# Company multiplied with its indices as TensorE's stationary operand, and movie's row sums closed block by block

### Which function is being tuned?

```python
def _norm_rows(emb, s):
    mask = s != 0
    safe = jnp.where(mask, s, jnp.ones_like(s))
    return jnp.where(mask[:, None], emb / safe[:, None], emb)
...
decades = d @ W_dec
decades = _norm_rows(decades, jnp.sum(d, axis=1))
movies = m @ W_mov
decades = _norm_rows(decades, jnp.sum(m, axis=1))
categories = _norm_rows(c @ W_cat, jnp.sum(c, axis=1))
persons = _norm_rows(p @ W_per, jnp.sum(p, axis=1))
companies = _norm_rows(q @ W_com, jnp.sum(q, axis=1))
return jnp.concatenate([decades, movies, categories, persons, companies], axis=1)
```

### What was edited?

Company's matmuls swap operands: 64 columns of indices become the stationary operand and the 64 weight columns move, so that the product has the batch on its partitions, and its row sums are four columns. Movie's "late" block goes away: its last adds go to the three running blocks, each of which is summed by quarter into the same four columns when the last add to it is done, the last of them ahead of the last unit's embedding. The narrow accumulator takes direct sums only. The last movie pieces are cut as 7, 5, 4+3, 3+2+2, 2+1+1 chunks in place of 6, 6, 4+3, 2+2+2+1, 1+1+1+1.

```diff
-             for slot in (((3, 3),), ((3, 1, -2),), ((3, -1), (3,)), ((1, -1), (2,), (1, -1), (1,)),
-                          ((1,), (1,), (1,), (1,)))]
+             for slot in (((3, 3, -1),), ((3, 2),), ((3, -1), (3,)), ((2, -1), (2,), (2,)), ((2,), (1,), (1,)))]
...
-N_LATE = 6
+N_LATE = 9
...
-            ADDS.append((_i, "late" if _i >= LATE_FROM else _p.chunks[_c], _c, _n))
+            ADDS.append((_i, _p.chunks[_c], _c, _n))
...
+LAST_NARROW = max(d for d in DIRECT if d[0] < LATE_FROM)
...
-SUM_AFTER = {"person": piece_units("person"), "company": piece_units("company"), "movie": UNITS_TO[LATE_FROM - 1]}
-PACK_BEFORE = FIRST_UNIT[LATE_FROM + 1]
+def adds_until_block(b):
+    return max(k + 1 for k, (i, name, c, n) in enumerate(ADDS) if name == "movie" and n > b)
...
+SUM_AFTER = {"person": piece_units("person"), "company": piece_units("company")}
+NARROW_UNTIL = UNITS_TO[LATE_FROM - 1]
+PACK_BEFORE = FIRST_UNIT[LATE_FROM + 2]
 CONVERT_AFTER = UNITS_TO[LATE_FROM + 2]
+CLOSE_AFTER = {UNITS_TO[LATE_FROM + 3]: 2, UNITS_TO[LATE_FROM + 6]: 1}
...
-        sum_ps = {name: psum(f"sum_ps_{name}", HALF) for name in ("person", "company")}
+        sum_ps = {"person": psum("sum_ps_person", HALF), "company": psum("sum_ps_company", QUARTERS)}
+        company_emb_ps = emb_ps["company"].rearrange("p (j f) -> p j f", j=QUARTERS)
...
-                    act.wait_ge(narrow_summed, 1)
+                    act.wait_ge(products, NARROW_UNTIL)
...
+            def finish_company():
+                dve.wait_ge(row_sums, 3)
+                invert(sum_ps["company"])
+                nc.vector.tensor_tensor(result["company"][:].rearrange("p (j f) -> p j f", j=QUARTERS), company_emb_ps,
+                                        by_factor(inverse[:, 0:QUARTERS]), ALU.mult).then_inc(finished["company"], 1)
...
+            def embed_by_quarter(ps, w, idx, opens=False, closes=False):
+                for j in range(QUARTERS):
+                    for h in range(0, P, FACTORS):
+                        last = nc.tensor.matmul(ps[h:h + FACTORS, j, :], idx[:, j * P + h:j * P + h + FACTORS], w,
+                                                start=opens and j == 0, stop=closes, skip_group_check=True)
+                return last
...
+                if name == "company":
+                    return embed_by_quarter(company_emb_ps, w, idx, opens=start, closes=stop)
...
+                if name == "company":
+                    return sum_by_quarter(sum_ps[name], idx, column[:, 0:1], opens=start, closes=stop)
...
+                    if u + 1 == len(UNITS):
+                        pe.wait_ge(summed, adds_until_block(0))
+                        sum_movie_by_quarter(block_of("movie", 0), closes=True).then_inc(row_sums, 1)
                     for b in range(n):
                         name = PIECES[i].chunks[c + b]
                         last = embed(name, weights(i, c + b), idx[:, b * BATCH:(b + 1) * BATCH],
...
-                if u + 1 == SUM_AFTER["movie"]:
-                    pe.wait_ge(summed, adds_until("movie"))
-                    for b in range(BLOCKS):
-                        last = sum_narrow(ones, block_of("movie", b), stop=(b == BLOCKS - 1))
-                    last.then_inc(narrow_summed, 1)
+                if u + 1 in CLOSE_AFTER:
+                    b = CLOSE_AFTER[u + 1]
+                    pe.wait_ge(summed, adds_until_block(b))
+                    sum_movie_by_quarter(block_of("movie", b))
...
-            pe.wait_ge(summed, adds_until("late"))
-            sum_by_quarter(movie_sum_ps, running["late"][:], ones[:, 0:1], closes=True).then_inc(row_sums, 1)
```

More of the change, by code:

```diff
@@ L132, in piece_units @@
     return UNITS_TO[max(i for i, p in enumerate(PIECES) if name in p.chunks)]
-SUM_AFTER = {"person": piece_units("person"), "company": piece_units("company"), "movie": UNITS_TO[LATE_FROM - 1]}
-PACK_BEFORE = FIRST_UNIT[LATE_FROM + 1]
+def adds_until_block(b):
[3 more added lines that the diff above has]
+PACK_BEFORE = FIRST_UNIT[LATE_FROM + 2]
 CONVERT_AFTER = UNITS_TO[LATE_FROM + 2]
+CLOSE_AFTER = {UNITS_TO[LATE_FROM + 3]: 2, UNITS_TO[LATE_FROM + 6]: 1}
+assert adds_until_block(2) <= ADDS_TO[LATE_FROM + 2] and adds_until_block(1) <= ADDS_TO[LATE_FROM + 6]
 FINISH_AFTER = {"category": 6, "person": adds_until("person") + 3, "company": adds_until("company") + 3}
@@ L158, in build @@
         running = {name: sb(f"running_{name}", [P, BLOCKS * BATCH]) for name in BIG}
-        running["late"] = sb("running_late", [P, BATCH])
         ones = sb("ones", [P, FACTORS])
@@ L189, in build @@
         summed = sem("summed")
-        narrow_summed = sem("narrow_summed")
         packed_copied = sem("packed_copied")
@@ L252, in _ @@
             nc.gpsimd.memset(decade_rows[0:A_DECADE, :], 0.0).then_inc(masks_set, 1)
-            for name in ("company", "movie", "late"):
+            for name in ("company", "movie"):
                 nc.gpsimd.memset(running[name][:], 0.0).then_inc(cleared, 1)
@@ L293, in invert @@
                 then(nc.vector.reciprocal(inverse[:, 0:columns], divisor[:, 0:columns]))
+            def finish_company():
[3 more added lines that the diff above has]
+                                        by_factor(inverse[:, 0:QUARTERS]), ALU.mult).then_inc(finished["company"], 1)
+                dve.wait_ge(finished["company"], 1)
             def finish(name, n):
@@ L311, in _ @@
                 else:
-                    if name in ("company", "movie", "late"):
-                        dve.wait_ge(cleared, 1 + ("company", "movie", "late").index(name))
+                    if name in ("company", "movie"):
+                        dve.wait_ge(cleared, 1 + ("company", "movie").index(name))
                     dve.wait_ge(summed, k)
@@ L324, in _ @@
                 if k + 1 == FINISH_AFTER["company"]:
-                    finish("company", 3)
+                    finish_company()
             dve.wait_ge(row_sums, 4)
@@ L385, in multiply_c, with sum_movie_by_quarter @@
                 return sum_narrow(ones[0:C_ROWS, :], idx)
+            def sum_movie_by_quarter(idx, closes=False):
+                opens = "movie by quarter" not in opened
+                opened.add("movie by quarter")
+                return sum_by_quarter(movie_sum_ps, idx, ones[:, 0:1], opens=opens, closes=closes)
             def block_of(name, b):
@@ L415, in _ @@
                             if i >= LATE_FROM:
-                                last = sum_by_quarter(movie_sum_ps, rows, ones[:, 0:1], opens=True)
+                                last = sum_movie_by_quarter(rows)
                             elif name == "movie":
-                                last = sum_narrow(ones, rows)
+                                last = sum_narrow(ones, rows, stop=(i, c + b) == LAST_NARROW)
                             else:
@@ L488 @@
     blocks = [b.reshape(2, FACTORS, HALF).transpose(0, 2, 1).reshape(BATCH, FACTORS) for b in out]
-    blocks[OUT_ORDER.index("decade")] = out[OUT_ORDER.index("decade")].reshape(
-        P, QUARTERS, FACTORS).transpose(1, 0, 2).reshape(BATCH, FACTORS)
+    for name in ("decade", "company"):
+        blocks[OUT_ORDER.index(name)] = out[OUT_ORDER.index(name)].reshape(
+            P, QUARTERS, FACTORS).transpose(1, 0, 2).reshape(BATCH, FACTORS)
     return np.concatenate(blocks, axis=1)
```

### What did one profiled run look like?

One profiled execution on the slowest core, in us unless ns is written; L12 is line 12 of the kernel. 1 busy time (PEld: TensorE's weight loads), 2 busy tenths in 40 slices (PEclk: granted clock), 3 DMA queues, 4 the chain that ended last, 5 costly groups with the idle time before them and its releaser, 6 DMA issues.

```text
span 132.6 us, 2463 instructions
## 1 busy us (share of the span) xinstructions
PE 109.5 (83%) x1050; PEld 66.4 (50%) x1050; DVE 89.5 (67%) x71; ACT 87.7 (66%) x95; POOL 4.2 (3%) x18
## 2 busy tenths in 40 slices
PE   0089999009999994994995899999999999699990
PEld 0057566005665652562563466666666546355670
DVE  0207190049999927935962999969999989888842
ACT  3286190039919928954982999959569598798660
POOL 7500000000000000000000000000000000000000
PEclk9999999965899999999999999999999999999999
DMA  4999998999989899998989999999999999999912
GB/s 125 407 433 423 434 516 356 500 389 434 456 367 516 356 489 400 434 450 367 523 356 417 439 417 419 431 439 406 439 428 421 418 425 414 409 411 399 349 39 79
DMA packets 4650, 52.81 MB, mean 398 GB/s; under 512 B 528, under 2 KB 1168, under 8 KB 2464
## 3 DMA queue, kind: packets, MB, share of 16 engines
q1 hardware_dynamic: 4496, 52.53, 94.1%
q10 hardware_dynamic: 144, 0.13, 0.3%
HBM read 52.01 MB, written 0.66 MB: 397 GB/s over the span
## 4 chain that ended last, share of the span: by engine, by line
DMA 52%; PE 41%; ACT 2%; SPq 2%; DVE 1%; issue 1%; ACTq 0%
DMA ring<-x_piece 52%; PE emb_ps_person L338 19%; PE emb_ps_movie L338 9%; PE sum_ps_person L338 5%; PE emb_ps_company L338 4%; ACT floats L273 2%; PE narrow_ps L361 2%; SPq L221 1%; PE sum_ps_company L338 1%; PE decade_ps L350 1%; DVE result_decade L329 0%; SPq L232 0%; SPq L231 0%; PE decade_ps L433 0%; DVE inverse L293 0%
## 5 line engine op out<-in xcount | busy, mean ns | idle before, releaser
L273 ACT CAST floats<-ring 128x1024 f32<-128x1024 int32 (+1 forms) x90 | 84.4, 1014 | 38.6 <-DMA ring<-x_piece 36.6
L338 PE MATMUL emb_ps_person<-floats,ring 128*64 128x256 f32 x388 | 49.3, 407 | 18.8 <-ACT floats L273 18.8
L316 DVE TENSOR_TENSOR running_person<-running_person,ring 128x1536 f32<-128x1536 f32 (+1 forms) x24 | 41.1, 1714 | 27.3 <-DMA ring<-x_piece 25.5
L338 PEld LDWEIGHTS emb_ps_person<-floats,ring 128*64 128x64 f32 x388 | 28.0, 145 | 37.9 <-ACT floats L273 17.9
L338 PE MATMUL emb_ps_movie<-floats,ring 128*64 128x256 f32 x232 | 28.0, 385 | 1.2 <-ACT floats L273 1.2
L316 DVE TENSOR_TENSOR running_movie<-running_movie,ring 128x1536 f32<-128x1536 f32 (+2 forms) x15 | 23.7, 1581 | 2.8 <-DMA ring<-x_piece 1.5
L338 PEld LDWEIGHTS emb_ps_movie<-floats,ring 128*64 128x64 f32 x232 | 15.3, 136 | 10.9 <-ACT floats L273 3.7
L338 PE MATMUL sum_ps_person<-floats,ones 128*64 128x256 f32 (+1 forms) x100 | 13.2, 379 | 0.0
L316 DVE TENSOR_TENSOR running_company<-running_company,ring 128x1536 f32<-128x1536 f32 x5 | 8.8, 1758 | 0.6
L338 PEld LDWEIGHTS sum_ps_person<-floats,ones 128*64 128x64 f32 (+1 forms) x100 | 7.3, 138 | 3.7 <-issue 0.2
L338 PE MATMUL emb_ps_company<-floats,ring 128*64 128x256 f32 x76 | 8.9, 379 | 0.0
(11 more groups left out here) (60 smaller groups left out, 28.9 us busy)
## 6 DMA issues: line engine op xcount, KB each, us to landing
ring<-x_piece SPq DMA_DIRECT2D x5, 4608.0 KB, 25.2
ring<-x_piece SPq DMA_DIRECT2D x7, 2304.0 KB, 17.3
ring<-x_piece SPq DMA_DIRECT2D x3, 1152.0 KB, 8.5
ring<-x_piece SPq DMA_DIRECT2D x2, 1728.0 KB, 21.8
ring<-x_piece SPq DMA_DIRECT2D x3, 576.0 KB, 18.7
ring<-x_piece SPq DMA_DIRECT2D x5, 288.0 KB, 17.9
ring<-x_piece SPq DMA_DIRECT2D x1, 864.0 KB, 21.3
mixed<-x_mixed SPq DMA_DIRECT2D x1, 640.0 KB, 6.5
```

The lines of the kernel that those rows point to most:

```text
L273: nc.scalar.copy(unit_floats(u)[:, 0:n * BATCH], indices(i, c, n)).then_inc(converted, 1)
L316: nc.vector.tensor_tensor(total, total, indices(i, c, n), ALU.add).then_inc(summed, 1)
L338: last = nc.tensor.matmul(ps[h * FACTORS:(h + 1) * FACTORS, :], w, idx[:, h * HALF:(h + 1) * HALF], start=start, stop=stop)
```

### How long did it take before?

| what | before |
|---|---|
| time, median of 3 | 134.39 us (134.39 to 134.45) |
| the profiled execution's own time | 134.43 us |
| its span | 132.6 us |
| TensorE matmuls busy | 109.5 us (83%), 1050 instructions |
| VectorE busy | 89.5 us (67%) |
| ScalarE busy | 87.7 us (66%) |
| loaded and stored | 52.81 MB, mean 398 GB/s |
| chain that ended last | DMA 52%, TensorE 41% |

### Faster or slower?

The kernel now needs 1.0% more time.

The changed kernel took 135.82 us (median of six, 135.23 to 136.27) against 134.39 us: a ratio of 1.0103, with a 95% interval of 1.0074 to 1.0131. It is slower by 1%, where 0.6% faster was forecast. The profiled execution took 136.15 us, its span 134.3 us.

The account below looks back on a forecast made before the run. TensorE bounded the end before; afterwards loads and VectorE would. The last quarter sum ends 0.9 us before 129.44, movie's last embedding, now after it, takes some, and 0.8 us is left: 133.6 us, range 133.1 to 135.2.

Parts of the forecast that it names:

- company's swapped matmuls: Company on TensorE: 128 matmuls with new weights replace 32 taking 3.45 us; taken at 0.45 us a chunk, 0.9 at worst.
- then loads and VectorE bound the end: Tail: with about 1.6 us less TensorE work, loads and VectorE's last adds, no longer TensorE, set the end.
- some 3 us of slack: TensorE after 80 us: the only room it was said to have for added work.
- Landings were kept as they were: Tail loads: queue full at 429 to 394 GB/s to 125 us, loads no earlier, landings 0.7 us apart.
- The last add: VectorE's tail: a two-chunk add of 1.23 us and two of about 0.7, ending at 127.9 to 128.2 us.
- the sum behind it: TensorE's last quarter sum, after the last add: ends near 128.5 us, 0.9 before 129.44.
- the tail's 56 narrow matmuls: Tail's narrow sums on TensorE, about 2.5 us; with the late block they give way to three quarter sums of 0.44 us.
- TensorE's saving: Tail: TensorE's work there shrinks by about 1.6 us in all.
- The strongest way to slower: Company on TensorE: halves don't overlap, sixteen chunks at 0.9 us add 7 us, giving 138 us; slower in all 0.24.

### Why was the prediction wrong?

The forecast was 133.6 us, faster; measured were 135.82 us, 1.0% slower. Movie's part of the change is a gain (133.70 us alone); company's part turns it into a loss (alone it took 135.5 to 136.4 us). Its swapped operands make 1386 matmuls where there were 1050, and that costs in two ways that run side by side. TensorE falls 4.52 us behind, and its last row sum, at 130.85 us, is what the end of the changed kernel waits for: this is the main cause of the measured time. The longer program also makes the last loads land about 1.4 us late, which by itself gave 135.02 us, with that sum at 129.83. The later of the two decides, so to mend one of them would leave the other.

- **The step that failed: company's swapped matmuls were priced by their own time on TensorE alone (0.45 us a chunk), and "then loads and VectorE bound the end", with clock and landings as before.** The embedding measured 3.73 us for eight chunks, 0.466 each, so that term was right. What the sum did not hold were two pauses of TensorE of 0.58 and 0.81 us in company's row sums and a granted clock of 0.66 over 100 to 105 us. Against the kernel with movie's part alone TensorE was done with the first full movie piece's embedding 4.52 us later: 0.55 from sixteen chunks' embedding (7.46 against 6.91), 1.39 from the pauses, 1.80 from that piece at the lower clock (5.25 against 3.45), and the rest, 0.8, from smaller shares of the same stretch. The prediction gave TensorE some 3 us of slack; of the 4.52 us, 2.29 were left at the last row sum (130.85 against 128.56). From 74 us on TensorE waited for no load and no cast, so loads on time would not have ended this kernel sooner.
- **Landings were kept as they were, and they moved.** With movie's part alone the last two-chunk piece landed at 124.71 us and the kernel took 133.70; with company's embedding swapped as well it landed at 126.13, TensorE came to wait for it, and the kernel took 135.02. Unused matmuls, 224 where the embedding adds 240, put into TensorE's idle time with company unswapped, did the same: 126.23 and 135.16 us. With the embedding swapped and about 150 other matmuls left out the landing came back to 124.71 and the time to 133.85. So it is the number of instructions, read in packets of 16 KB (8 before, 11 after), not what they compute. Each read holds one DMA engine for about 1.55 us. With eight reads before the loads end no engine is left behind; with nine one, and with ten two, finish 1.5 us behind the rest, and with them the last pieces.
- The Trainium skill's page "Runtime: NRT & Kernel Launch" (section "Instruction fetch mechanics") says that a sequencer streams its program in blocks of 16 KiB through a DMA queue of its own, and that crossing into a new block is mostly hidden. The block size agrees with the trace (0.18 MB in 11 packets). The cost to the loads, which fill the engines to the end here, is not hidden: 1.3 us from 8 packets to 10 (133.70 to 135.02).
- With company's embedding alone swapped there was one pause of 0.89 us and no fall of the clock from 84 us on; with its row sums alone, neither. The fall was seen where both are done by quarter, in both profiles of such kernels, behind the pauses and a stretch of one-column matmuls. That these brought it about is argued from the order in time; no run took them apart, and the cause of the fall stays open. That the pauses are waits for instructions is likely: in both kernels the second comes 125 matmuls after the first, 250 instructions with their weight loads, where a packet holds 252 (2772 by 11), and each pause ends 1.3 to 1.5 us after the read of a packet does. It is not shown by a run either.
- **Right: movie's part.** The last add was said to end at 127.9 to 128.2 us, the sum behind it near 128.5, and the time to be 133.6. With this part alone the last add ended at 127.77 (118.92 + 8.85), the sum at 128.56, and the kernel took 133.70 us, a ratio of 0.9957: a gain of 0.4% where 0.6% was forecast. One term of the sum was misread: the tail's 56 narrow matmuls, put at 2.5 us, stand at 2.08 us in the chain of before (0.57 + 0.36 + 0.36 + 0.79), so that TensorE's saving by the same sum is 1.2 us and not 1.6. That changed little, since the loads set this kernel's end.
- **The strongest way to slower was the wrong one.** It was that the two halves of the array would not overlap, at 0.9 us a chunk and 138 us. At 0.466 us a chunk they do. The cost came with the number of instructions, which the prediction counted (32 matmuls become 128) and priced only by TensorE's time for them.

### What carries over to other kernels?

Where loads fill the DMA engines to the end, a longer instruction stream is traffic of its own: before splitting a matmul into four smaller ones of the same total time, compare the instruction queue's packets on the page and ask which loads finish behind them. The smaller matmuls' time is not all that they cost TensorE either: of the 4.52 us by which it fell behind, 0.55 were their own. In the tail, take landing times from the trace only if the change adds no DMA work, however small it is in bytes: 0.03 MB more of instructions (0.16 against 0.13 of 52.8 MB) cost 1% of the time, since a load is complete only when its slowest engine is. Where two things are late, ask which of them the end waits for: a cause that is well shown, as the late loads are here, can still be hidden behind another. And test the parts of a joint change one by one: here a gain of 0.4% was hidden behind a loss.

### What did the runs show of the hardware?

- A read of 16 KB of instructions held one DMA engine for 1.54 to 1.56 us, with movie's part alone: its own 1.05 us, and 0.5 us by which the next load packet took longer.
- The delay of the loads came as a step, not in proportion: with 8 or 9 instruction packets the two-chunk piece landed at 124.71 to 124.74 us, with 10 at 126.13 and 126.23, and with 11 it was taken up no later than with 10 (126.15). What counts are the packets read while loads still run: eight in the kernels with 8 and 9, nine in those with 10, ten with 11. Past 126.8 us no engine was still loading with eight reads, one was with nine, and two were with ten.
- 160 matmuls with one moving column took 5.17 us (32 ns each) when they alternated between the two halves of the array and four columns, and 159 took 13.55 us when all wrote one column of one half, part of it at the lower clock; a later group of 33 of these, at a clock of 1.00, took 1.84 us to the next matmul (58.11 less 56.27), 56 ns each. Which of the two, the half or the column, makes the difference was not tried.
- Matmuls with 64 moving columns and a new stationary operand each ran at 29 ns (3.73 us by 128), weight loads included, hardly more than those with one column (27 ns, 16 in 0.44 us).
